# Scaling the update gate on ScalarE, moving waits and operations around it, and narrower last matmuls in a recurrent kernel

### What is the reference?

```python
def cell(h, x):                       # layer 0, 512 steps
    gi = x @ W_ih + b_ih
    gh = h @ W_hh + b_hh
    r = sigmoid(i_r + h_r); z = sigmoid(i_z + h_z)
    n = tanh(i_n + r * h_n)
    return (1.0 - z) * n + z * h
...
def _derivative(q, p, drive):         # layer 1, 512 steps, 4 derivatives each
    i_couple = tanh(q) @ coupling.T
    dq = q - q ** 3 / 3.0 - p + drive + i_couple + bias
    dp = EPSILON * (q + ALPHA - BETA * p)
    return dq, dp
...
x = x + gru(cond, x)
x = x + fhn(cond, cond, x)            # its drive is the x that layer 0 has made
x = x + block_attention(x); x = x + grid_sample(x, cond)
```

### Which lines change?

- `omz` (one minus the update gate) is multiplied by the scale of h on ScalarE into a new tile `omzs` (`scaled_omz`), for half a after `stage_terms(0)` and for half b in stage 2 between the tanh of half a and of half b. `weigh` becomes a plain tensor-tensor product of `omzs` and `cand`. `split_tanh` becomes a plain subtraction.
- On VectorE `base(2)` goes ahead of `sum_gates(1)`, and `weigh(1)` and `new_high(1)` each go one place later, behind `cubic(3)` and `base(3)`. Several pairs of waits change places, and some are dropped (`clip`, half b of `sum_stage`).
- On ScalarE `candidate(1)` goes behind the square; `plain_h` waits for x1 in steps 2 and 3 only. On GpSimd `keep_part(1)` goes from s = 1 to s = 2.
- On TensorE the matmuls with n = 1 or 3 and k = 3, four in a stage and two for each half, move 8 columns once.

```diff
@@ -116,6 +116,7 @@
         gates = sb("gates", [P, HALVES, HG])
         rz = sb("rz", [P, HALVES, 2 * HC])
         omz = sb("omz", [P, HALVES, HC])
+        omzs = sb("omzs", [P, HALVES, HC])
         gated = sb("gated", [P, HALVES, HC])
         narg = sb("narg", [P, HALVES, HC])
         cand = sb("cand", [P, HALVES, HC])
@@ -255,6 +256,7 @@
 
         h_parts, gibase_ready, ka_read, h_ready = sem_ab("h_parts"), sem("gibase_ready"), sem("ka_read"), sem("h_ready")
         gate_mm, gate_sum, rz_ready, omz_ready = sem_ab("gate_mm"), sem_ab("gate_sum"), sem_ab("rz_ready"), sem_ab("omz_ready")
+        omzs_ready = sem_ab("omzs_ready")
         gated_ready, narg_ready, cand_ready = sem_ab("gated_ready"), sem_ab("narg_ready"), sem_ab("cand_ready")
         kept_ready, fresh_ready, hi_ready, hs_ready = sem_ab("kept_ready"), sem_ab("fresh_ready"), sem_ab("hi_ready"), sem_ab("hs_ready")
 
@@ -353,8 +355,8 @@
 
             def first_drive(v):
 
+                pool.wait_ge(phat_ready, v)
                 pool.wait_ge(uhat_ready, v)
-                pool.wait_ge(phat_ready, v)
                 pool.tensor_tensor(drive0[:, :], uhat[:, :], phat[:, :], ALU.subtract).then_inc(drive0_ready, 1)
 
             def new_x(t):
@@ -406,7 +408,7 @@
                     if s == 1 and tail <= T:
                         next_x1(tail, now)
                         next_uhat(tail)
-                    if s == 1 and gru <= T:
+                    if s == 2 and gru <= T:
                         keep_part(1, gru)
 
                 if tail <= T:
@@ -480,6 +482,8 @@
                 act.reg_load(r, kap[0:1, n:n + 1].bitcast(i32))
             k_unh = act.alloc_register("act_scale_h")
             act.reg_load(k_unh, inv[0:1, 0:1].bitcast(i32))
+            k_h = act.alloc_register("act_scale_up")
+            act.reg_load(k_h, scale[0:1, 2:3].bitcast(i32))
             k_minus = act.alloc_register("act_scale_minus")
             act.reg_load(k_minus, kap[0:1, 5:6].bitcast(i32))
             k_c = act.alloc_register("act_scale_c")
@@ -500,6 +504,11 @@
                 act.activation(rz[:, x, :], gates[:, x, HC:HG], ACT.Sigmoid, scale=k_gate).then_inc(rz_ready[x], 1)
                 act.activation(omz[:, x, :], gates[:, x, 2 * HC:HG], ACT.Sigmoid, scale=k_minus).then_inc(omz_ready[x], 1)
 
+            def scaled_omz(x, v):
+
+                act.wait_ge(omz_ready[x], v)
+                act.activation(omzs[:, x, :], omz[:, x, :], ACT.Copy, scale=k_h).then_inc(omzs_ready[x], 1)
+
             def candidate(x, v):
 
                 act.wait_ge(narg_ready[x], v)
@@ -507,9 +516,9 @@
 
             def plain_h(v):
 
-                for x in range(HALVES):
-                    act.wait_ge(hs_ready[x], v)
-                if v > 1:
+                act.wait_ge(hs_ready[1], v)
+                act.wait_ge(hs_ready[0], v)
+                if v in (2, 3):
                     act.wait_ge(x1_ready, v - 1)
                 act.activation(h[:, :], hs[:, v % 2, :], ACT.Copy, scale=k_unh).then_inc(h_ready, 1)
 
@@ -517,6 +526,8 @@
                 gate_input(v)
                 sigmoids(0, v)
                 sigmoids(1, v)
+                scaled_omz(0, v)
+                scaled_omz(1, v)
                 candidate(0, v)
                 candidate(1, v)
                 plain_h(v)
@@ -574,10 +585,10 @@
                                        scale=k_stage[s]).then_inc(tanh_ready[s][a], 1)
                         if s == 1 and a == 0 and gru <= T:
                             candidate(0, gru)
+                        if s == 2 and a == 0 and gru <= T:
+                            scaled_omz(1, gru)
                     if s == 2:
                         stage_terms(2)
-                        if gru <= T:
-                            candidate(1, gru)
                     arg, s_next = (in_halves(qnext[:, :]), 0) if s == 3 else (qt, s + 1)
                     if s < 3 or tail <= T:
                         act.activation(in_halves(sq[:, s_next, :]), arg, ACT.Square,
@@ -589,6 +600,8 @@
                             sigmoids(0, gru)
                         act.wait_ge(cub_ready, stage_count(1, now))
                         stage_terms(0)
+                        if gru <= T:
+                            scaled_omz(0, gru)
                         if 3 <= tail <= T:
                             plain_h(tail)
                     if s == 1:
@@ -598,6 +611,8 @@
                         stage_terms(1)
                         if gru <= T:
                             sigmoids(1, gru)
+                    if s == 2 and gru <= T:
+                        candidate(1, gru)
                     if s == 2 and gru < T:
                         gate_input(gru + 1)
                     if s == 3 and tail <= T:
@@ -770,9 +785,9 @@
 
             def sum_gates(x, v):
 
+                dve.wait_ge(gate_mm[x], v)
                 if x == 0:
                     dve.wait_ge(gibase_ready, v)
-                dve.wait_ge(gate_mm[x], v)
                 dve.tensor_reduce(gates[:, x, :], gate3[x].rearrange("p s c -> p c s")[:, 0:HG, :],
                                   AX.X, ALU.add).then_inc(gate_sum[x], 1)
 
@@ -790,15 +805,14 @@
 
             def weigh(x, v):
 
-                dve.wait_ge(omz_ready[x], v)
                 dve.wait_ge(cand_ready[x], v)
-                dve.scalar_tensor_tensor(fresh[:, x, :], omz[:, x, :], s_h, cand[:, x, :],
-                                         ALU.mult, ALU.mult).then_inc(fresh_ready[x], 1)
+                dve.wait_ge(omzs_ready[x], v)
+                dve.tensor_tensor(fresh[:, x, :], omzs[:, x, :], cand[:, x, :], ALU.mult).then_inc(fresh_ready[x], 1)
 
             def new_high(x, v):
 
+                dve.wait_ge(fresh_ready[x], v)
                 dve.wait_ge(kept_ready[x], v)
-                dve.wait_ge(fresh_ready[x], v)
                 if v < T:
                     if x == 0:
                         dve.wait_ge(ka_read, v)
@@ -813,9 +827,9 @@
 
             def h_low(x, v):
 
-                dve.wait_ge(hi_ready[x], v + 1)
                 if v > 0:
                     dve.wait_ge(hs_ready[x], v)
+                dve.wait_ge(hi_ready[x], v + 1)
                 dve.tensor_tensor(part_of(x, 1), in_k(hs_of(x, v)), part_of(x, 0), ALU.subtract).then_inc(h_parts[x], 1)
 
             dve.wait_ge(in_rows, 80)
@@ -840,9 +854,9 @@
             def split_tanh(s, a, v, ready, n):
 
                 dve.wait_ge(ready, n)
-                dve.scalar_tensor_tensor(tpart[:, s % 2, a * HK:(a + 1) * HK, 1, :],
-                                         tfull[:, a * HC:(a + 1) * HC].rearrange("p (k b) -> p k b", b=B), 1.0,
-                                         tpart[:, s % 2, a * HK:(a + 1) * HK, 0, :], ALU.mult, ALU.subtract).then_inc(t_parts[s][a], 1)
+                dve.tensor_tensor(tpart[:, s % 2, a * HK:(a + 1) * HK, 1, :],
+                                  tfull[:, a * HC:(a + 1) * HC].rearrange("p (k b) -> p k b", b=B),
+                                  tpart[:, s % 2, a * HK:(a + 1) * HK, 0, :], ALU.subtract).then_inc(t_parts[s][a], 1)
 
             for a in range(HALVES):
                 split_tanh(0, a, 1, tanh0_ready, a + 1)
@@ -880,10 +894,11 @@
 
             def sum_stage(s, a, v):
 
-                dve.wait_ge(base_ready, stage_count(s, v))
                 dve.wait_ge(stage_mm[s][a], v)
-                if a == 0 and s in (1, 2):
-                    dve.wait_ge(qterm_ready[s], v)
+                if a == 0:
+                    dve.wait_ge(base_ready, stage_count(s, v))
+                    if s in (1, 2):
+                        dve.wait_ge(qterm_ready[s], v)
                 dve.tensor_reduce(qt[:, a, :] if s < 3 else qnext[:, a * HC:(a + 1) * HC],
                                   stage3[a].rearrange("p s c -> p c s")[:, 0:HC, :],
                                   AX.X, ALU.add).then_inc(stage_sum[s][a], 1)
@@ -891,9 +906,6 @@
             def clip(v):
 
                 dve.wait_ge(stage_sum[3][1], v)
-                if v > 1:
-                    dve.wait_ge(q1plain_ready, v - 1)
-                dve.wait_ge(qterm_ready[0], v)
                 dve.scalar_tensor_tensor(q1[:, :], qnext[:, :], clampq[:, 0:1], lowest,
                                          ALU.min, ALU.max).then_inc(q1_ready, 1)
 
@@ -932,8 +944,9 @@
                 if gated_step:
                     new_high(0, gru)
                     new_h_full(0, gru)
+                base(2, now)
+                if gated_step:
                     sum_gates(1, gru)
-                base(2, now)
                 if gru < T:
                     h_low(0, gru)
 
@@ -945,13 +958,12 @@
                     argument(1, gru)
                 split_tanh(3, 0, now, tanh_ready[2][0], now)
                 split_tanh(3, 1, now, tanh_ready[2][1], now)
+                cubic(3, now)
                 if gated_step:
                     weigh(1, gru)
-                cubic(3, now)
+                base(3, now)
                 if gated_step:
```

(7 more changed lines are left out.)

### What does the profiler show before the change?

The page is one execution under the profiler, slowest core; times in us unless marked ns, Lnnn a source line. Parts: engine busy times, 40 slices in busy tenths (PEclk is TensorE's granted clock), DMA queues, the critical chain, the costliest instruction groups (busy, mean ns, idle before and its releaser), DMA issues.

```text
span 3659.7 us, 298613 instructions
## 1 busy us (share of the span) xinstructions
PE 3546.2 (97%) x115469; PEld 3220.4 (88%) x115469; DVE 2998.4 (82%) x20699; ACT 2574.2 (70%) x22689; POOL 1507.0 (41%) x6169
## 2 busy tenths in 40 slices
PE   8989999999999999999999999999999999999978
PEld 4479999999999999999999999999999999999954
DVE  2078888888888888888888888888888888888876
ACT  3257777777777777777777777777777777777753
POOL 0034444444444444444444444444444444444421
PEclk9999999999999999999999999999999999999978
DMA  3000000000000000000000000000000000000001
GB/s 127 23 25 1 1 1 1 1 1 1 1 1 1 1 1 1 1 1 1 1 1 1 1 1 1 1 1 1 1 1 1 1 1 1 1 1 1 1 2 46
DMA packets 9454, 24.45 MB, mean 7 GB/s; under 512 B 557, under 2 KB 601, under 8 KB 8793
## 3 DMA queue, kind: packets, MB, share of 16 engines
q1 hardware_dynamic: 8832, 19.92, 1.5%
q10 hardware_dynamic: 88, 0.02, 0.0%
HBM read 15.75 MB, written 4.19 MB: 5 GB/s over the span
## 4 chain that ended last, share of the span: by engine, by line
PE 79%; DVE 14%; issue 4%; ACT 3%; DVEq 0%; DMA 0%; ACTq 0%; POOL 0%; POOLq 0%
PE psum L1180 43%; PE psum L1138 29%; PE psum L1108 5%; DVE psum L887 2%; DVE tpart L843 2%; DVE gates L776 2%; ACT tpart L571 1%; PE psum L1283 1%; DVE psum L878 1%; DVE psum L866 1%; DVE fresh L795 1%; DVE narg L787 1%; DVE hs L812 1%; ACT tfull L573 1%; DVE hpart L819 0%
## 5 line engine op out<-in xcount | busy, mean ns | idle before, releaser
L1180 PE MATMUL psum<-tpart,cpl 128*128 128x32 f16 x65536 | 1995.8, 177 | 34.1 <-DVE tpart L843 15.0
L1180 PEld LDWEIGHTS psum<-tpart,cpl 128*128 128x128 f16 x65536 | 1788.7, 96 | 150.9 <-DVE tpart L843 41.5
L1138 PE MATMUL psum<-hpart,whh 128*128 128x32 f16 x49152 | 1622.9, 176 | 28.8 <-DVE hpart L819 24.4
L1138 PEld LDWEIGHTS psum<-hpart,whh 128*128 128x128 f16 x49152 | 1404.1, 96 | 91.5 <-DVE hpart L819 30.4
L843 DVE SCALAR_TENSOR_TENSOR tpart<-tfull,tpart 128x8 f16<-128x8 f32 x4096 | 668.4, 163 | 146.6 <-ACT tfull L573 9.9
L571 ACT ACTIVATE tpart<-psum 128x8 f16<-128x8 f32 x3072 | 544.0, 177 | 245.8 <-DVE psum L887 177.2
L887 DVE TENSOR_REDUCE psum<-psum 128x8 f32<-128x24 f32 x3072 | 585.5, 192 | 133.9 <-PE psum L1180 12.2
L573 ACT ACTIVATE tfull<-psum 128x8 f32<-128x8 f32 x3072 | 529.2, 172 | 0.0
L571 ACT ACTIVATE tpart<-qnext 128x8 f16<-128x8 f32 x1024 | 213.9, 209 | 434.6 <-DVE qnext L887 434.5
L535 ACT ACTIVATE qterm<-psum 128x16 f32<-128x16 f32 x3072 | 400.6, 184 | 111.0 <-DVE psum L866 109.1
L374 POOL TENSOR_TENSOR kept<-rz,hs 128x8 f32<-128x8 f32 x1024 | 209.2, 204 | 466.5 <-ACT rz L500 465.6
(11 more groups left out here) (152 smaller groups left out, 4040.5 us busy)
## 6 DMA issues: line engine op xcount, KB each, us to landing
xrow<-in_x_dram SPq DMA_DIRECT2D x4, 1024.0 KB, 11.3
out_dram<-space SPq DMA_DIRECT2D x16, 256.0 KB, 2.0
wih<-in_L_cond_W_ih_dram SPq DMA_DIRECT2D x3, 1024.0 KB, 9.6
space<-in_L_cond_W_hh_dram SPq DMA_DIRECT2D x1, 3072.0 KB, 18.6
space<-in_L_cond_coupling_dram SPq DMA_DIRECT2D x1, 1024.0 KB, 19.2
xrow<-in_cond_dram SPq DMA_DIRECT2D x1, 1024.0 KB, 4.7
wih<-in_L_cond_Wk_dram SPq DMA_DIRECT2D x1, 1024.0 KB, 5.6
wih<-in_L_cond_Wo_dram SPq DMA_DIRECT2D x1, 1024.0 KB, 8.0
```

Source lines behind the costliest of these rows:

```text
L1138: mm = pe.matmul(gate_out[x][:, :, :, c * B:(c + 1) * B], whh[:, w, k, n * P:(n + 1) * P], copies_in(hpart[:, k, :, :]), start=(c == 0 and ...
L1180: mm = pe.matmul(stage_out[a][:, :, :, col:col + B], cpl[:, w, k, n * P:(n + 1) * P], copies_in(tpart[:, s % 2, k, :, :]), start=(col == 0 ...
```

### How long did it take before?

| | |
|---|---|
| time, median of 3 (lowest to highest) | 3659.87 us (3658.0 to 3660.68) |
| the profiled execution: its time, its span | 3661.45 us, 3659.7 us |
| PE, PEld busy | 97%, 88% |
| DVE, ACT, POOL busy | 82%, 70%, 41% |
| mean granted TensorE clock | 0.989 |
| chain that ended last, by engine | PE 79%, DVE 14%, issue 4%, ACT 3% |

### What happened to the run time?

New time over old: 0.9651, so faster.

The changed kernel takes 3532.41 us, median of 4 runs (3530.89 to 3533.15), against 3660.27 us before. The ratio is 0.9651, 95% interval 0.9634 to 0.9667: 127.9 us less, 3.5%, or 0.25 us for each of some 510 steps. The forecast was 3584 us, 76 us less.

What follows compares the result with a forecast made beforehand. It took TensorE's weight loads as a 1.50 us stage floor, with waits for VectorE above it. Stage 2's 0.03, stage 3's 0.11 and the waits' 0.01 made 0.15 us a step, 76 us over 510 steps: 3584 us, range 3525 to 3650.

Steps and rivals of the forecast that it cites:

- the shorter weighting: VectorE, stages 1 to 2 and 3: plain product, 227 to about 162 ns, 0.065 us less each; stage 2 counts 0.03.
- the new order of VectorE's operations: Stage 3: cubic and base ahead of the GRU's products remove bubbles before the reduction, about 0.05 us.
- the dropped waits: Waits removed by the change: perhaps 0.01 us a step gained.
- the one with room: Stage 3, at 1.76 us, lies 0.26 us above the floor; it gives about 0.11 us.
- a floor: Every stage: 1.50 us is the least, from stage 0's 57 weight loads, 1.47 us of them, on TensorE.
- The narrow matmuls: TensorE: fewer moved columns give next to nothing, since weight loads, 1.47 us for 57, set the pace.
- the clock: Granted clock expected to stay at 1.00; a lower one from fewer moved columns would slow the kernel (slower: 0.10).

Runs made afterwards that it cites:

- the waits alone: The kernel before with only the change's wait edits (their new places and the dropped ones), nothing else: 3531.94 us, ratio 0.9651.

### Why the prediction had the direction right and the size too small

**The main cause.** The semaphore waits make the gain: those that were moved within their lists, for which the forecast had no term, and those that were dropped, for which it had 0.01 us a step.
**What the forecast counted.** It added up 0.15 us a step: 0.09 us for the shorter weighting, 0.05 us for the new order of VectorE's operations, 0.01 us for the dropped waits. The step that failed is the last term. The waits are worth 0.13 us a step (66 us) in the changed kernel, which took 3598.4 us with them put back, and 0.25 us a step (128 us) in the kernel before. The other two terms, 0.14 us a step or 71 us, come near what the change gains without its waits: those 3598.4 us are 62 us less than the kernel before. Which of the other parts makes these 62 us was not run on the old waits; beside the new waits they are worth nothing together, as the waits alone reach 3531.9 us. So the forecast named real gains, but not the ones that the measured time needs. That 3532.4 us still lies within its 3525 to 3650 us is the width of the range, near its lower end, and not the mechanism.

**Where the time came off.** The forecast took stage 3 as the one with room. It was: its mean fell from 1.758 to 1.526 us, twice the 0.11 us that were forecast. The room was put down to a slow product and to bubbles that a new order would fill. With the old order put back the changed kernel took 3553.6 us, so the order holds 21 us of it, near the 0.05 us a step (25 us) of the estimate. But with the waits alone, in the old order, the kernel took no longer than with the whole change. The likely reason is that the order gives back what another part costs: ScalarE now makes the candidate of half b after the square, 0.20 us after VectorE's first split of that stage (`split_tanh`) begins where it is 0.13 us with the waits alone, and in the old order the weighting then begins at 0.48 us where the waits alone have 0.38 us. That this later candidate is the whole 21 us was not run by itself.

**The shorter product.** The forecast had it at 0.065 us twice, of which 0.09 us a step counted. Its duration came out as read, from 227 to 168 ns. Its worth did not: with the three-operand product put back (and the scaling off ScalarE) the changed kernel took 3537.1 us, 5 us or 0.01 us a step more, within the uncertainty. The shorter product does bring the operations behind it forward, the reduction of half a in stage 3 by 0.06 us (0.91 us after VectorE's first split of the stage began, and 0.97 us with the longer product). But the reduction of half b came at 1.21 us in both, as it waits for its own matmuls, and the 0.06 us end there. The low part of h, and with it TensorE's start of stage 0, also came 0.05 us later with the longer product (stage 3 took 1.579 us), and stage 0 was shorter by as much (1.556 against 1.609 us). The forecast counted the product as time on the path and did not ask what half b waits for.

**Stage 0.** The forecast called 1.50 us a floor. Stage 0 lay at it and grew to 1.61 us. TensorE's work is the same (1.47 us of weight loads in either). Two things are in this. The change moved the wait for the base (the terms that VectorE puts into PSUM beside the matmuls' sums) out of the first place, and the reduction of half a now starts 0.10 us after the base, where the median was 0.04 us. With that one wait put first again the kernel took 3500.3 us, 32 us less than the change, and stage 0 took 1.546 us. So the change itself left a quarter of its own gain behind, by the same mechanism that made it. The rest is where the stage is taken to begin: with the waits alone the distance is 0.10 us too and stage 0 takes 1.523 us, but stage 3 takes 1.627 us. Stages 3 and 0 together are 3.270 us before, 3.150 us with the waits alone, 3.136 us in the changed kernel and 3.082 us with the one wait put first.

**The narrow matmuls and the clock** came out as forecast: all matmuls wide again took 3536.2 us, 4 us more and inside the uncertainty, and the granted clock stayed at 1.00 in the loop with the fewer columns.

**The dropped waits.** Leaving the dropped ones out and putting only the places back took 3564.9 us, so that about half of the 66 us is theirs. The instructions of the program agree with the reading: 299,638 with all waits put back and 297,078 in the changed kernel, 2,560 or 5 a step fewer, one for each of the four sums of half b and one for the clip. For half b the dropping also leaves the matmuls' wait as the one carried; which share is the missing instruction and which the place was not separated.

**Not run by themselves** were the low part of the tanh as a plain subtraction, GpSimd's product one stage later, and ScalarE's candidate behind the square. As the waits alone reach the whole gain, none of them adds to it that can be told.

### What carries over to other kernels?

Read the distance from the end of the event to the start of the operation, not only durations: where it differs between operations on one engine (here 0.04 and 0.11 us), look at which wait the operation carries. Put the wait for the event that comes last first in its list, for each place of the code by the trace, since a helper used in four stages can have a different last event in each; and drop a wait that an earlier one already covers. On this chain of short operations that was worth 128 us by itself, where the shorter operation, the new order and the rest of the change were worth 62 us without it and nothing on top of it. Before a shorter operation is counted, look for what the next stage's release waits for: here half b waited for its matmuls in any case. And parts that are worth something alone can be worth nothing together, so put them on both kernels, the one before and the one after.

### What was not expected of the hardware?

- The start after the late event on VectorE: 0.03 to 0.04 us where the operation carries the wait, 0.10 to 0.11 us where a separate wait instruction ahead of it has it, 0.065 us of them from the start of that instruction.
- A three-operand operation of 227 ns in place of one of 168 ns on VectorE, twice in a step of 6.2 us and with one ScalarE operation fewer for each: 5 us of 3532, not to be told from nothing. The reduction of half a came 0.06 us later by it and that of half b did not.
